# A graph network on one core: transposes of the first pass in later slots, and a mixer with two step counters

### What is the reference?

```python
# x: (4096, 128), adj: (4096, 4096)
h = _layernorm(x)
node = h @ W1
t = jnp.einsum('nk,nkf->nf', node, jnp.einsum('nc,kcf->nkf', h, W2))
x = x + jax.nn.relu(adj @ t + node @ b)          # first pass over adj: x1
u = _layernorm(x)                                # "normed rows"
fx = u @ W_fx.T + b_fx                           # 8 heads of 64
xm = u @ W_x.T + b_x
sw = jax.nn.softmax((xm @ W_slice.T + b_slice) / temp, axis=-1)   # "softmax rows", 8 x 64 a node
st = einsum('bhnc,bhng->bhgc', fx, sw) / (sw.sum(2) + 1e-05)
# mixer (hydra) on the 64 slices
zxbcdt = st @ in_w.T
dt = softplus(dt + dt_bias)                      # "step sizes"
xBC = silu(conv(xBC))                            # 3 taps
# scan over 64 steps in both directions with keep = exp(-dt * exp(A_log)), skip, gate, norm
ot = (rmsnorm(y * silu(z)) * norm_w) @ out_w.T
x = x + einsum('bhgc,bhng->bhnc', ot, sw) @ out_w.T + out_b
# then a second pass over adj for two products, a small MLP, and a mixture of 8 experts (top 2)
```

### Which lines change?

In `post1` of all engines the transposes of the normed rows and what follows them move from slot 3 to slot 4, and so on by one slot; the transposes of the softmax rows and the sums move from slots 11 to 14 to slots 14 to 17. The slots now reach 19, so those above 15 run in the next block (or, for the last block, in a further round), ahead of that block's own slot: `rounds` gives the list. VectorE gets one more wait, for the sums of the block before, ahead of writing `xn_n`. The loops over blocks are written out instead of being hardware loops. In the mixer the step sizes get a counter of their own (KEEP), their operations stand between the convolution taps, and the mixer is written as numbered steps that run one after the other.

```diff
+        MIXER = [... "exp", "plus", "recip", "silu", "x_ps", "mix", "xdt", "y_ps", "y", ...]
+        KEEP = ["dt_neg", "dt_exp", "dt_plus", "dt_ln", "dt", "dt_a", "dt_a_min", "keep", "spread", "keep_ps", "scan"]
+        POST1 = 19
+        def rounds(ib, u):
+            return [(u + NU * k, ib - 1 - k) for k in (1, 0) if u + NU * k <= POST1 and 0 <= ib - 1 - k < NB]
 # TensorE, post1
-                if slot == 3:
+                if slot == 4:
                     pe.wait_ge(sem("lb_xn"), b + 1)
...
-                if 4 <= slot < 8:
+                if 5 <= slot < 9:
...
-                if 11 <= slot < 15:
-                    q = slot - 11
+                if 14 <= slot < 18:
+                    q = slot - 14
                     pe.wait_ge(sem("sw_ok"), TB * b + q + 1)
...
-            pass1(0, True)
-            with pe.Fori(1, NB) as ib:
-                pass1(ib, False)
-            for slot in range(NU):
-                post1(slot, NB - 1)
+            for ib in range(NB):
+                for u in range(NU):
...
+                    for slot, b in rounds(ib, u):
+                        post1(slot, b)
+            for ib in (NB, NB + 1):
+                for u in range(NU):
+                    for slot, b in rounds(ib, u):
+                        post1(slot, b)
 # ScalarE, post1: slot 4 -> 5, 7..10 -> 8..11 (exponentials), 12..15 -> 15..18 (copies of the transposed rows)
 # VectorE, post1: 5..8 -> 6..9 (logits, maxima), 8..11 -> 9..12 (sums, reciprocals), and
                 if slot == 2:
                     ln_newton(dve, b + NB, "ln", ve[:], r0[:], r1[:], r2[:], rs[:])
+                    if b > 0:
+                        dve.wait_ge(sem("sums_ps"), TB * b)
                     ln_apply(lambda q: ps[:, 2, q * P:(q + 1) * P], lambda q: xn_n[:, q, 0:D], rs, "lb_xn")
...
-                if slot == 15:
+                if slot == 19:
                     dve.wait_ge(sem("sums_ps"), TB * (b + 1))
 # GpSimd, post1: 6..9 -> 7..10 (subtract the maximum), 9..12 -> 10..13 (divide)
 # Mixer, VectorE (ScalarE and TensorE alike)
+                if t == 22:
...
+                    mixer_after(dve, "pad")
+                    keep_done(nc.vector.scalar_tensor_tensor(dtn, dtu, -1.0, dtu, ALU.mult, ALU.max))
+                    tap(2, "pad")
+                if t == 23:
+                    keep_after(dve, "dt_exp")
+                    keep_done(nc.vector.tensor_scalar(dtn, dtn, 1.0, None, ALU.add))
+                    tap(1, "tap0")
+                if t == 24:
+                    keep_after(dve, "dt_ln")
+                    keep_done(nc.vector.scalar_tensor_tensor(dtv, dtu, 0.0, dtl, ALU.max, ALU.add))
...
+                    tap(0, "tap1")
+                if t == 26:
+                    keep_after(dve, "keep")
+                    nc.vector.memset(mix, 0.0)
+                    keep_done(nc.vector.tensor_tensor(decay, ...))
...
+                if t == 29:
+                    mixer_after(dve, "recip")
...
+                    keep_after(dve, "keep_ps")
+                    keep_done(nc.vector.tensor_tensor_scan(scan.rearrange("p h t -> p (h t)"), ps[:, 6, :], rperm, 0.0,
+                                                           ALU.mult, ALU.add))
```

More of the change, by code:

```diff
@@ L184, in build_network @@
         MIXER = ["den", "rden", "norm", "slices_ps", "slices", "st_ps", "st", "in_ps", "pad", "tap0", "tap1", "tap2",
-                 "exp", "plus", "recip", "silu", "x_ps", "dt_neg", "dt_exp", "dt_plus", "dt_ln", "dt", "dt_a", "dt_a_min",
-                 "keep", "spread", "keep_ps", "scan", "skip", "xdt", "y_ps", "y",
+                 "exp", "plus", "recip", "silu", "x_ps", "mix", "xdt", "y_ps", "y",
                  "gated_raw", "square", "ms", "ms_ln", "ms_guess", "ms_n1", "ms_n2", "ms_root", "gated", "gated_ps",
                  "ygt", "ot_ps", "ott", "msl_ps", "msl"]
+        KEEP = ["dt_neg", "dt_exp", "dt_plus", "dt_ln", "dt", "dt_a", "dt_a_min", "keep", "spread", "keep_ps", "scan"]
         def mixer_after(eng, step):
@@ L194, in mixer_done, with keep_after, keep_done @@
             ins.then_inc(sem("mixer"), 1)
+        def keep_after(eng, step):
+            eng.wait_ge(sem("keep"), KEEP.index(step) + 1)
+        def keep_done(ins):
+            ins.then_inc(sem("keep"), 1)
         def pairs(b):
@@ L527, in post1 @@
                     last.then_inc(sem("xnt_ps"), 1)
-                if 4 <= slot < 8:
-                    q = slot - 4
+                if 5 <= slot < 9:
+                    q = slot - 5
                     if q == 0:
@@ L548, in post1 @@
                     last.then_inc(sem("sums_ps"), 1)
-            def pass1(ib, first):
+            for ib in range(NB):
                 for u in range(NU):
                     s = u % RING
-                    if first:
+                    if ib == 0:
                         pe.wait_ge(sem("x0_rest"), UJ * (u + 1))
@@ L560, in pass1 @@
                     last.then_inc(sem("unit_used"), 1)
-                    if not first:
-                        post1(u, ib - 1)
-            pass1(0, True)
-            with pe.Fori(1, NB) as ib:
-                pass1(ib, False)
-            for slot in range(NU):
-                post1(slot, NB - 1)
[L571 to L626, removed]
@@ L627, in _, with mixer_pe @@
-            mixer_done(last)
+                    for slot, b in rounds(ib, u):
[4 more added lines that the diff above has]
+                        post1(slot, b)
+            def mixer_pe(t):
+                if t == 18:
+                    mixer_after(pe, "norm")
+                    for hb in range(HB):
+                        nc.tensor.transpose(ps[:, 2, hb * P:(hb + 1) * P], tn[:, hb, :], ident[:])
+                    for hb in range(HB):
+                        last = nc.tensor.matmul(ps[0:1, 3, hb * P:(hb + 1) * P], hrr[:, hb:hb + 1], ident[:], start=True, stop=True)
+                    mixer_done(last)
+                if t == 20:
+                    pe.wait_ge(sem("mixer_in"), 16 * 13)
+                    mixer_after(pe, "slices")
+                    for h in range(HEADS):
+                        o = HP * (h % 2)
+                        dst = ps[o:o + HP, 0, (h // 2) * G:(h // 2 + 1) * G]
+                        nc.tensor.matmul(dst, wfxt[:, h * HP:(h + 1) * HP], slices_t[:, h * G:(h + 1) * G], start=True, stop=False)
+                        last = nc.tensor.matmul(dst, bfx[0:1, h * HP:(h + 1) * HP], rrow[0:1, h * G:(h + 1) * G],
+                                                start=False, stop=True)
+                    mixer_done(last)
+                if t == 21:
+                    mixer_after(pe, "st")
+                    for m in range(6):
+                        w, c = (P, DI + m * P) if m < 4 else (64, 2 * DI + (m - 4) * 64)
+                        for kb in range(4):
+                            nc.tensor.matmul(ps[0:w, 2, m * 64:(m + 1) * 64], hin[:, kb, c:c + w], st_t[:, kb, 0:64],
+                                             start=(kb == 0), stop=(kb == 3))
+                    for kb in range(4):
+                        last = nc.tensor.matmul(ps[:, 3, 0:16], st_t[:, kb, :], hin[:, kb, NIN - 16:NIN], start=(kb == 0), stop=(kb == 3))
+                    mixer_done(last)
+                    for kb in range(4):
+                        last = nc.tensor.matmul(ps[0:64, 4, :], st_t[:, kb, 0:64], hin[:, kb, 0:DI], start=(kb == 0), stop=(kb == 3))
+                    last.then_inc(sem("gate_step"), 1)
+                if t == 27:
+                    keep_after(pe, "spread")
+                    keep_done(nc.tensor.matmul(ps[:, 6, :], sameside, decay.rearrange("p h t -> p (h t)"), start=True, stop=True))
+                if t == 32:
+                    mixer_after(pe, "silu")
+                    for mb in range(4):
+                        nc.tensor.transpose(ps[:, 2, mb * P:(mb + 1) * P], xtd[:, mb, :], ident[:])
+                    nc.tensor.matmul(ps[:, 7, 0:64], bt[0:64, :], ct[0:64, :], start=True, stop=True)
+                    for mb in range(4):
+                        last = nc.tensor.matmul(ps[0:64, 0, 0:HEADS], xtd[:, mb, 0:64], fcdt[:, mb, :], start=(mb == 0), stop=(mb == 3))
+                    mixer_done(last)
+                if t == 35:
+                    mixer_after(pe, "xdt")
+                    for h in range(HEADS):
+                        last = nc.tensor.matmul(ps[0:64, 6, h * HP:(h + 1) * HP], mix[:, h, :], xdt[:, h, :], start=True, stop=True)
+                    mixer_done(last)
+                if t == 40:
+                    mixer_after(pe, "gated")
+                    for b in range(4):
+                        last = nc.tensor.transpose(ps[:, 2, b * 64:(b + 1) * 64], yy[0:64, b * P:(b + 1) * P], ident[0:64, 0:64])
+                    mixer_done(last)
+                if t == 42:
+                    mixer_after(pe, "ygt")
+                    for ob in range(4):
+                        for b in range(4):
```

(211 more changed lines are left out.)

125 lines of the change are left out of this document (96 added, 29 removed).

### What did one profiled run look like?

One profiled execution on the slowest core, in us unless ns is written; L12 is line 12 of the kernel. 1 busy time (PEld: TensorE's weight loads), 2 busy tenths in 40 slices (PEclk: granted clock), 3 DMA queues, 4 the chain that ended last, 5 costly groups with the idle time before them and its releaser, 6 DMA issues.

```text
span 1255.6 us, 16703 instructions
## 1 busy us (share of the span) xinstructions
PE 1079.4 (86%) x4803; PEld 833.8 (66%) x4803; DVE 809.5 (64%) x1906; ACT 618.1 (49%) x1134; POOL 480.4 (38%) x435
## 2 busy tenths in 40 slices
PE   5999879897889876668999999999999961999982
PEld 4777657576667664444878787777878741888761
DVE  4999857877777664538546474564746533777764
ACT  3888755555555541025444444444444420777760
POOL 1777736645674552022001312213032122355561
PEclk9999889999989896659999999999999995999995
DMA  7930186665766635010665655646466412576645
GB/s 252 424 135 0 57 280 214 210 205 188 224 210 200 193 126 174 1 67 17 234 218 153 216 184 199 232 155 218 153 219 224 141 51 86 214 249 234 233 157 211
DMA packets 65950, 224.78 MB, mean 179 GB/s; under 512 B 12177, under 2 KB 13873, under 8 KB 59634
## 3 DMA queue, kind: packets, MB, share of 16 engines
q1 hardware_dynamic: 60338, 211.82, 50.0%
q0 software_dynamic: 4992, 10.36, 2.3%
q10 hardware_dynamic: 576, 2.10, 0.4%
HBM read 185.80 MB, written 38.45 MB: 179 GB/s over the span
## 4 chain that ended last, share of the span: by engine, by line
PE 51%; issue 16%; DVE 14%; POOL 11%; DMA 3%; ACT 3%; SPq 0%; DVEq 0%; POOLq 0%; ACTq 0%
PE ps L258 13%; PE ps L260 13%; PE ps L259 13%; POOL scratch_y L1740 3%; DVE t_al L247 3%; POOL t_al L247 2%; DVE t_acc L1159 2%; POOL t_lg L1645 2%; PE ps L668 2%; PE ps L669 2%; PE ps L546 1%; DMA t_raw<-in_adjt 1%; POOL t_lg L1650 1%; ACT t_ah L239 1%; DVE t_acc L1156 1%
## 5 line engine op out<-in xcount | busy, mean ns | idle before, releaser
L247 DVE TENSOR_TENSOR t_al<-t_raw,t_ah 128x1024 fp32r<-128x1024 f32 x224 | 296.0, 1328 | 226.8 <-ACT t_ah L239 226.5
L239 ACT ACTIVATE t_ah<-t_raw 128x1024 fp32r<-128x1024 f32 x256 | 267.9, 1055 | 241.3 <-PE ps L260 198.0
L1714 POOL DMA_INDIRECT scratch_slots<-t_xs,t_sli x64 | 67.5, 1055 | 171.2 <-DVE t_sli L1487 154.2
L258 PE MATMUL ps<-t_ah,t_x0h 128*128 128x512 f32 x256 | 123.1, 481 | 8.8 <-DVE t_al L247 5.5
L247 POOL TENSOR_TENSOR t_al<-t_raw,t_ah 128x1024 fp32r<-128x1024 f32 x32 | 86.3, 2697 | 111.9 <-ACT t_ah L239 111.9
L1740 POOL DMA_INDIRECT scratch_y<-t_yo,t_idx x92 | 88.8, 965 | 83.2 <-ACT t_yo L1047 61.6
L258 PE MATMUL ps<-t_ah,t_x2h 128*128 128x512 f32 x256 | 115.0, 449 | 3.2 <-issue 3.2
L259 PE MATMUL ps<-t_al,t_x0h 128*128 128x512 f32 x256 | 106.3, 415 | 0.0
L260 PE MATMUL ps<-t_ah,t_x0l 128*128 128x512 f32 x256 | 106.0, 414 | 0.0
L260 PE MATMUL ps<-t_ah,t_x2l 128*128 128x512 f32 x256 | 100.6, 393 | 0.0
L258 PE MATMUL ps<-t_ah,t_xnh 128*128 128x512 f32 x256 | 100.5, 392 | 0.0
(11 more groups left out here) (329 smaller groups left out, 2314.5 us busy)
## 6 DMA issues: line engine op xcount, KB each, us to landing
t_raw<-in_adjt SPq DMA_DIRECT2D x256, 512.0 KB, 4.1
t_wbuf<-scratch_weights SPq DMA_DIRECT2D x23, 1028.0 KB, 5.1
scratch_slots<-t_zi SPq DMA_DIRECT2D x16, 1056.0 KB, 25.3
scratch_weights<-t_wst SPq DMA_DIRECT2D x8, 1028.0 KB, 5.9
t_xr<-scratch_slots SPq DMA_DIRECT2D x23, 264.0 KB, 4.9
t_hin<-in_hin SPq DMA_DIRECT2D x1, 2336.0 KB
t_res<-in_xt SPq DMA_DIRECT2D x1, 2048.0 KB, 17.7
t_m1raw<-in_m SPq DMA_DIRECT2D x8, 256.0 KB, 6.0
```

The lines of the kernel that those rows point to most:

```text
L239: nc.scalar.activation(ah[:, s, :], raw[:, s, :], ACT.Copy).then_inc(sem("rounded"), 1)
L247: which.tensor_tensor(al[:, s, :], raw[:, s, :], ah[:, s, :].bitcast(F32), ALU.subtract).then_inc(lo_sem(u), 1)
L258: nc.tensor.matmul(o, wh, mh, start=start, stop=False)
L1714: nc.gpsimd.indirect_dma_start(out=xg, out_offset=bass.IndirectOffsetOnAxis(ap=sli[:, c, q:q + 1].bitcast(U32), axis=0), in_=xs[:, c, q, : ...
```

### What were the times without the change?

| | us |
|---|---|
| median of 3 runs | 1257.17 |
| lowest, highest | 1255.12, 1259.05 |
| the profiled execution's own time | 1257.33 |
| its span in the profile | 1255.6 |
| TensorE busy (matmuls) | 1079.4 (86%) |
| VectorE busy | 809.5 (64%) |
| ScalarE busy | 618.1 (49%) |
| GpSimd busy | 480.4 (38%) |

### What happened to the run time?

The kernel now needs 2.6% less time.

| | before | after |
|---|---|---|
| median, us | 1256.35 (4 runs, 1255.12 to 1259.05) | 1223.61 (4 runs, 1219.26 to 1225.86) |
| ratio, 95% interval | | 0.9735 [0.9711, 0.9759] |
| the profiled execution's own time, its span | 1257.33, 1255.6 | 1219.26, 1217.5 |

What follows compares the result with a forecast made beforehand. The prediction took TensorE to set the pace in the first pass, where the change acts. Its sum was 1257 - 29 (waits) - 3 (mixer) + 1 (tail) = 1226 us, range 1210 to 1247.

Steps and rivals of the forecast that it cites:

- The waits that were to go: First pass, TensorE's waits for softmax rows (14.1 us in five blocks) and normed rows (12.3 us): normed goes, most of softmax too.
- What comes back: First pass: TensorE, now early, can meet GpSimd's split of the last unit; 4.2 of 5.7 us a block counted on.
- I count on 4.2 of the 5.7 us a block: First pass: part of TensorE's waits on the block before expected to go, 29 us in seven blocks.
- where the text looked first: First pass: GpSimd's split of the last unit, behind softmax subtractions and multiplies; splits take 2.35 us each.
- The remark that VectorE's 31 us of work a block leave it little room: First pass: VectorE, 80% and 71% busy in two stretches, has little room if a block takes 35 us.
- The fear about GpSimd: First pass: the last unit's split stands behind softmax subtractions and multiplies, so TensorE, now early, can meet it.
- a term too large: First pass: TensorE's saved waits, 4.2 us a block, 29 us in seven blocks.
- 3 us were forecast for the step sizes: Mixer: the step-size chain, alone on the path for 6.3 us, moves between convolution taps; 3 us saved, VectorE time remains.
- The tail was to cost 1 us: Last block of the first pass: its tail takes on leftover softmax slots, about 1 us more.
- The loops written out were priced at nothing: Loops over blocks: unrolling them was given no gain or cost.
- The way to the other side: First pass: producers set 40 us a block, waits only move, longer tail outweighs mixer: 1262 us; chance of slower 0.04.

### Why was the prediction right, and which term was mis-sized?

**The outcome.** 1226 us were forecast within 1210 to 1247, 1223.6 us measured. The main cause is the shift of the slots in the first pass: with all slots put back, and the rest of the change kept, the kernel took 1251.95 us, so the slots are worth 28.3 of the 32.7 us. They work in two ways. TensorE no longer waits for normed and softmax rows: over the seven blocks, 32.5 us shorter in the profiles, its idle time fell by 19.3 us. And it keeps its full clock there, which by its busy time is about 9 us; the other 4 us are work that moved behind those blocks.

**The waits that were to go.** It was said that TensorE would come to the normed rows after they are ready, and that most of the wait for softmax rows would go. Both held: over seven blocks the waits of 14.7 and 20.3 us are gone, but for 1.6 us in the first block, which has no leftover softmax slots ahead. In a later block TensorE came to the normed rows 10.3 us after the sum for x1, against 6.3 us before, and they were ready at 7.9 us. The reason given for the normed rows, the later slot and the leftover softmax slots ahead of it, held too, but the leftover slots are enough: with the normed rows put back by one slot, and the softmax rows left three slots late, the wait was 3.2 us, 2.7 of it in the first block.

**What comes back: the mis-sized term.** "I count on 4.2 of the 5.7 us a block" gave 29 us, all as time without waiting. In the profiled executions the seven blocks gained 32.5 us, but TensorE's idle time fell by only 19.3 us, 2.8 us a block: more came back than the 1.5 us a block that was allowed. Nor was it where the text looked first. GpSimd's split of the last unit costs TensorE 1.7 us in all seven blocks. What is left are many short waits: for VectorE's splits (7.6 us) and ScalarE's copies of softmax rows (5.3 us), both new, and for x1 (5.9 us, before 7.7). ScalarE now waits 52.6 us for blocks of adj, against 8.7 us before. The remark that VectorE's 31 us of work a block leave it little room held: it is busy 32.5 of 36.0 us. The fear about GpSimd was right for another kernel: with the normed rows and all that follows one slot earlier, that split stands behind three divisions instead of two, and TensorE waits 15.4 us for it (1230.12 us).

**What the sum left out: the clock.** The other part of the gain is the granted clock of those blocks, 0.93 before and 0.99 after: about 9 us less busy time for the same products, beside 4 us of work that only moved behind those blocks. The trace of before had shown it: after the wait for softmax rows the products start 0.42 us apart, at a granted clock of 0.50 for 3.4 us, then 0.23 us. With the kernel before left as it is, and extra products whose results are not used put into its two waits, the clock was 0.99 and the time 1240.13 us, 16.0 us less, though no transfer or dependence of the program was changed. So the forecast came out near because a term too large and a term left out made up for each other, which was luck.

**Mixer, tail and loops.** 3 us were forecast for the step sizes, 3.8 us measured in the profiled mixer, and 4.2 us by the medians with all slots put back. The tail was to cost 1 us and cost 1.5 us. The loops written out were priced at nothing; with the slots put back the blocks took 40.5 us, as before (40.6 us).

**The way to the other side.** That the producers set the block's 40 us, and each wait only moves, was wrong: the block fell to 36.0 us, and VectorE's rows show no wait for the sums. It was also wrong in its weaker form: with the softmax rows only one slot late, their wait stayed at 18.3 us and the block still fell to 37.3 us.

**Left open.** The profiled execution of after is 4.4 us shorter than the median of its four runs, and the trace does not say which stage varies. How the 28.3 us divide between shorter waits and the higher clock is not shown: lost clock is in part made up by a shorter wait later in the block. With the softmax rows only one slot later, a block at a clock of 0.95 and the next at 1.00 both took 37.9 us. What sets the remaining 22.1 us of idle time was not tested. ScalarE's waits point to the loading of adj, but VectorE is busy 90% of the seven blocks, and a transfer of adj starts only when VectorE or GpSimd has split the unit that had its place in the ring.

### What carries over to other kernels?

Work that runs in slots beside a pipelined product should be asked for a few slots after it can be ready; count the slots of every engine that feeds it, since a slot's shift also changes what stands ahead of what in the queue of a shared engine. A wait of TensorE is worth more than its length where the rows behind it run at the lower clock: look at the spacing of the products behind a wait before pricing it, and whether a later wait takes the loss up. If a wait can't be moved, harmless products in it can pay: here 16.0 us.

### What did the runs show of the hardware?

In the kernel before, the granted clock was 1.00 through an idle time of 2.49 us and the first 1.2 us of work behind it, then 0.50 for 3.4 us (products 0.42 us apart), then 1.00 again (0.23 us apart); these are the levels of 1.2 and 2.4 GHz. The Trainium skill's page TensorE: Matmul & The Clock Gate, Part 1, says that "the default state is throttled, and activity releases the throttle"; the trace agrees, in that products filling the waits kept the spacing at 0.24 us. An idle time of like length isn't always followed by the lower clock. With the softmax rows only one slot later, a wait of 2.94 us for them was followed by a clock of 1.00, and with the normed rows put back, a wait of 2.21 us for GpSimd's split was followed by products 0.23 us apart.

```profile
403.65 0.50 PE L270 MATMUL ps<-t_ah,t_x0h 128*128 128x512 f32 x1 [2.21 <-POOL t_al L259]
403.99 0.39 PE L271 MATMUL ps<-t_al,t_x0h 128*128 128x512 f32 x1
404.22 0.40 PE L272 MATMUL ps<-t_ah,t_x0l 128*128 128x512 f32 x1
```

The short waits for x1 have a visible source. After the change, VectorE's step that makes x1 took 2.13 to 2.15 us in six blocks, each time beside a split on GpSimd, and 0.69 us where GpSimd was not splitting (at 433.52 us). One such pair in the timeline of after, GpSimd's row and VectorE's row:

```profile
363.65 2.41 POOL L259 TENSOR_TENSOR t_al<-t_raw,t_ah 128x1024 fp32r<-128x1024 f32 x1 [0.91 <-ACT t_ah L251]
```

```profile
364.45 2.15 DVE L1223 SCALAR_TENSOR_TENSOR t_xn_t<-t_pre,t_res 128x512 f32<-128x512 f32 x1
```

The split ends at 366.06 us, and VectorE's step 0.54 us later. The Trainium skill's page SBUF — State Buffer, in the section on SBUF's two separate sides, says that VectorE and GpSimd share a pair of ports as an exclusive lock, which an operation of VectorE with two inputs in SBUF needs too, against one of GpSimd that reads SBUF; this pair of rows agrees.
